# Turning the inverted softmax sums onto the output's rows: transposes in place of fp32 products with the identity

**Trace summary.** The page is one execution under the profiler, slowest core; times in us unless marked ns, Lnnn a source line. Parts: engine busy times, 40 slices in busy tenths (PEclk is TensorE's granted clock), DMA queues, the critical chain, the costliest instruction groups (busy, mean ns, idle before and its releaser), DMA issues.

```text
span 368.9 us, 5643 instructions; the slowest of 8 cores (346.1 to 368.9 us)
## 1 busy us (share of the span) xinstructions
PE 261.9 (71%) x1861; PEld 211.1 (57%) x1861; DVE 217.2 (59%) x1125; ACT 99.1 (27%) x288; POOL 26.8 (7%) x67
## 2 busy tenths in 40 slices
PE   5889999999999999989899000000035158899982
PEld 5576668888989987659778000000034116799861
DVE  0346552445323345543826689999999888554464
ACT  1347660323111156654142310000000000141460
POOL 2000000100000163001001200000000000000600
PEclk9888888888888888889999655555558555999997
DMA  7998998000000391000000000000010000000000
GB/s 190 279 330 245 343 325 230 0 0 2 0 0 2 99 300 59 0 2 3 0 2 4 5 18 9 1 1 0 4 24 12 0 0 3 0 2 1 2 1 9
DMA packets 12000, 23.10 MB, mean 63 GB/s; under 512 B 3385, under 2 KB 5569, under 8 KB 11586
## 3 DMA queue, kind: packets, MB, share of 16 engines
q1 hardware_dynamic: 11970, 22.73, 20.7%
HBM read 22.04 MB, written 0.07 MB: 60 GB/s over the span
## 4 chain that ended last, share of the span: by engine, by line
PE 54%; DVE 30%; issue 7%; DMA 3%; ACT 3%; POOL 2%; SPq 1%; POOLq 0%; DVEq 0%; ACTq 0%
PE bank L663 9%; PE bank L293 8%; PE bank L351 7%; DVE arena L1177 7%; DVE best L1173 6%; PE bank L649 5%; DVE best L1167 4%; PE bank L362 4%; DVE arena L1348 3%; PE bank L381 3%; DMA arena<-w_wq 2%; PE bank L1440 2%; PE bank L1451 2%; PE bank L400 2%; ACT probs L437 2%
## 5 line engine op out<-in xcount | busy, mean ns | idle before, releaser
L293 PE MATMUL bank<-ident 128*128 128x128 f32 x352 | 52.9, 311 | 72.1 <-DVE arena L1177 70.0
L293 PEld LDWEIGHTS bank<-ident 128*128 128x128 f32 x352 | 49.6, 223 | 73.7 <-issue 70.4
L351 PE MATMUL bank<-work 128*128 128x256 f32 (+1 forms) x160 | 36.6, 438 | 0.0
L663 PE MATMUL bank<-xnT,arena 128*128 128x256 f32 x128 | 35.2, 439 | 0.0
L1167 DVE TENSOR_TENSOR best<-arena 64x16 f32<-64x16 f32 x158 | 26.6, 169 | 8.0 <-DMA arena<-arena 2.3
L663 PEld LDWEIGHTS bank<-xnT,arena 128*128 128x128 f32 x128 | 27.7, 222 | 4.9 <-DVE work L730 0.3
L437 ACT ACTIVATE probs<-logit,nmx 128x256 f32<-128x256 f32 x48 | 24.0, 501 | 21.7 <-DVE nmx L476 12.9
L351 PEld LDWEIGHTS bank<-work 128*128 128x128 f32 (+1 forms) x160 | 25.9, 213 | 6.9 <-issue 2.6
L1177 DVE TENSOR_TENSOR_SCAN arena<-best,arena 64x17 f32<-64x17 f32 x158 | 29.3, 185 | 0.1
L362 PE MATMUL bank<-ident,probs 128*128 128x128 f32 x160 | 25.3, 303 | 2.9 <-ACT probs L437 1.7
L286 POOL TENSOR_TENSOR rstd<-ve,neghalf 128x2 f32<-128x2 f32 (+1 forms) x8 | 5.2, 648 | 294.9 <-DVE ve L277 294.9
(11 more groups left out here) (290 smaller groups left out, 403.1 us busy)
## 6 DMA issues: line engine op xcount, KB each, us to landing
arena<-w_g SPq DMA_DIRECT2D x1, 2176.0 KB, 11.5
arena<-w_u SPq DMA_DIRECT2D x1, 2176.0 KB, 18.2
arena<-w_d SPq DMA_DIRECT2D x1, 2176.0 KB, 23.1
arena<-w_w SPq DMA_DIRECT2D x1, 2048.0 KB, 18.9
arena<-w_gate SPq DMA_DIRECT2D x1, 1792.0 KB, 14.4
arena<-w_up SPq DMA_DIRECT2D x1, 1792.0 KB, 19.3
arena<-w_wk SPq DMA_DIRECT2D x1, 512.0 KB, 5.6
arena<-w_wv SPq DMA_DIRECT2D x1, 512.0 KB, 7.0
```

The source lines that it names most:

```text
L293: pe.matmul(bk[:, 0:P], ident[:, :], ident[:, :], start=True, stop=True)
L351: last = pe.matmul(scores_at[u % 4][:, n * S:(n + 1) * S], qh, kh, start=True, stop=True)
L663: last = pe.matmul(bk[n % 2][:, c * S:(c + 1) * S], wt[:, o:o + P], xnT[:, :], start=True, stop=True)
```

**Old kernel.**

| what | value |
|---|---|
| time, median of 3 runs | 354.86 us (354.83 to 354.89) |
| profiled execution, slowest core (core 4) | span 368.9 us, mean granted TensorE clock 0.778 |
| profiled execution, core 0 | span 348.4 us, clock 0.846 |
| TensorE busy (core 4) | 261.9 us, 71% of the span |
| VectorE busy (core 4) | 217.2 us, 59% |
| ScalarE busy (core 4) | 99.1 us, 27% |
| share of TensorE in the chain that ended last | 54% |
| share of VectorE in that chain | 30% |

**Computes.**

```python
# first attention
logits = jnp.einsum('bhno,bhmo->bhnm', q, k)
attn = jax.nn.softmax(logits, axis=-1)
ctx = jnp.einsum('bhnm,bhmo->bhno', attn, v)
out = jnp.einsum('bhno,hod->bnd', ctx, projection_kernel) + projection_bias
...
# second attention (rotary positions, ALiBi, mask); the last one is alike, for 128 queries of a core
attn = jax.nn.softmax(scores, axis=-1)
out = jnp.einsum('bhqk,bhkd->bhqd', attn, V)
```

**Patch.** Products with the identity become transposes. In the two attentions with head size 8, the table of inverted sums is now written twice side by side (128 columns in place of 64), so that one transpose fills all 128 partitions where two products of 64 rows stood. The table of slots by token in the routed layer is turned by a transpose too.

```diff
                         for t in range(T):
-                            last = pe.matmul(bO[c % 2][:, S + t * P:S + (t + 1) * P],
-                                             rwide[:, c % 2, t * P:(t + 1) * P], ident[:, :], start=True, stop=True)
+                            last = pe.transpose(bO[c % 2][:, S + t * P:S + (t + 1) * P],
+                                                rwide[:, c % 2, t * P:(t + 1) * P], ident[:, :])
...
                     for t in range(tq):
-                        for m in range(T):
-                            last = pe.matmul(bO[1 - z][m * 64:m * 64 + 64, S + t * P:S + (t + 1) * P],
-                                             rwide[:, z, t * 64:(t + 1) * 64], ident[:, :], start=True, stop=True)
+                        last = pe.transpose(bO[1 - z][:, S + t * P:S + (t + 1) * P],
+                                            rwide[:, z, t * P:(t + 1) * P], ident[:, :])
...
                             for i in range(2):
-                                dst = v3(rwide[:, z, t * 64 + i * 32:t * 64 + (i + 1) * 32], HS)
-                                last = dve.tensor_copy(dst, by[t][:, :, i].unsqueeze(2).to_broadcast([P, 4, HS]))
+                                dst = rwide[:, z, t * P:(t + 1) * P].rearrange("p (m i s e) -> p m i s e", m=T, i=2, e=HS)
+                                last = dve.tensor_copy(dst[:, :, i], by[t][:, :, i].unsqueeze(1).unsqueeze(3)
+                                                       .to_broadcast([P, T, 4, HS]))
...
             for t in range(T):
-                last = pe.matmul(bLN[:, 256 + t * E1:256 + (t + 1) * E1], sel[:, S + t * P:S + (t + 1) * P],
-                                 ident[0:E1, 0:E1], start=True, stop=True)
+                last = pe.transpose(bLN[:, 256 + t * E1:256 + (t + 1) * E1], sel[:, S + t * P:S + (t + 1) * P],
+                                    ident[0:E1, 0:E1])
```

**After the run.** Faster: a run takes 0.63% less time than it did.

The kernel with the change takes 0.9937 of the time of the kernel before (95% interval 0.9918 to 0.9956). Of the 354.86 us measured first that is 352.6 us, 2.2 us less (1.6 to 2.9). The plain median of its 20 executions is 367.38 us, because in 11 of them some cores ran at a mean granted clock under 0.79 and the slowest of them took over 363 us, as also happens to the kernel before (7 of 20 over 370 us); the ratio leaves such executions out.

What follows compares the result with a forecast made beforehand. The prediction took TensorE to bound the first attention. Its terms (2.7 first attention, 0.65 second, 0.15 last, 0.2 to 0.3 slot turn) were summed to 3.75 us, giving 351.2 us, range 350.3 to 353.0 us.

Steps and rivals of the forecast that it cites:

- the bound: First attention: TensorE sets the pace, busy without a gap from 35 to 40 us, with granted clock 1.00.
- the largest term of the sum: First attention: eight pairs each give back 0.38 us, one lost in a wait, so seven pairs give 2.7 us.
- the price of two transposes: First attention's turn of inverted sums: about 0.26 us, from eight transposes in 1.02 us, replacing four records at 0.64 us.
- The gain of a pair: First attention: each pair of heads gives back 0.38 us when two transposes replace four records.
- the gain of only one pair: First attention: one pair's saving, just before TensorE waits for ScalarE near 48.6 us, only lengthens that wait.
- The second attention: Two turns each give back about 0.4 us, wider broadcast copies cost 0.1 us more; together 0.65 us.
- The slot turn: Routed layer, 0.61 us on the chain: should lose about half a product's work, 0.2 to 0.3 us.
- the last attention: A 0.44 us turn becomes one transpose; the earlier turn is likely covered by a ScalarE wait, so 0.15 us.
- The strongest way to a slower kernel: ScalarE's exponentials hold first attention, wider copies cost 0.3 us per second-attention half, turns win less: about 355.7 us; slower 0.02.
- What was won early was kept to the end: Whole kernel: nothing later waits for a load still under way, so early gains should last to the end.

**Why the prediction was right and wrong.**

The prediction said 351.2 us; its terms add to 3.75 us, which would be 351.1. The change won 2.2 us by the ratio of the times (1.6 to 2.9) and 2.6 us by spans at the same clock. The direction, the place and the bound were right; the largest term of the sum, 2.7 us for the first attention, was too big.

- **The main cause of the gain: fewer records on TensorE where TensorE bounds the work.** A record is one instruction in the profile; a full fp32 product with the identity leaves two, a transpose one. In the first attention the turn of the inverted sums of each pair of heads went from four records to two, from 0.64 to 0.37 us, and the period of a pair from 3.74 to 3.47 us. The stage gave 1.6 us of the whole 2.6. That the period follows TensorE was shown: with each transpose of a turn made twice the turn and the period both grew by 0.22 us. With the products put back in the first attention alone its stage took 31.6 us again, as before the change.
- **The step that failed: the price of two transposes, 0.26 us, taken as a quarter of a row of eight that takes 1.02 us.** Two transposes take 0.37 us. A turn is a fixed part of 0.15 us and 0.11 us for each transpose, shown by the doubled transposes (0.59 us for four). The row of eight holds the fixed part once, too (0.15 and eight times 0.11 us), and the division spread it. The fixed part was inside the old 0.64 us and stayed; only the records went. The gain of a pair is 0.27, not 0.38 us. Seven pairs lose 0.8 us of the forecast by this. The fixed part isn't the wait for the inverted sums: with this wait moved ahead of the products before it, the turn still took 0.37 us. It is absent between transposes: with the transposes of the probabilities right behind the turn, the ten together took 1.26 in place of 1.39 us. Nor does going from products to transposes cost it by itself: in the second attention eight transposes right behind score products with weights of 128 by 128 take 0.87 us, 0.109 us apiece, before and after the change. The fixed part shows behind products whose weights have 64 rows or 64 or 32 columns; why is open. The Trainium skill, on the page "TensorE: Matmul & The Clock Gate", in the section on loading the stationary operand, prices a weight load by its columns; by its formula an estimate for 128 columns is 107 ns. The 0.11 us by which each further transpose lengthens the turn is close to it, but no run here shows that the load sets it.
- **A second part of the same term: a new wait.** The prediction let the gain of only one pair fall into a wait, the one for ScalarE near the end of the attention; that wait is there. There is a second: the products of the last pair wait for VectorE's multiplication. From the end of the products ahead to their own end it took 1.69 us with the old turn of 0.64 us between and takes 1.67 us now, since 0.21 us stand idle beside the shorter turn. So this pair gives 0.02 us in place of 0.27. That takes another 0.2 to 0.3 us. Both parts make 1.0 of the 1.1 us between the forecast 2.7 and the measured 1.6 us.
- **The second attention: the total right, its terms not.** 0.65 us forecast (its own terms, two turns at 0.4 less 0.1, add to 0.7), 0.6 measured. The turn at its end gave 0.22 us, less than the 0.4 us forecast, for the same reason as above, and the wider copies cost 0.06 us, also less than the 0.1 forecast. The turn in its middle gave 0.4 us (from the start of the products with the values ahead of it to the end of the score products behind it 3.07 us before, 2.67 after), but only 0.22 us of it in the turn itself; the score products behind it took 0.19 us less, which the prediction had not foreseen. That the sum came out is partly luck.
- **The slot turn and the last attention: right in size.** The turn of the slot table lost 0.32 us; 0.3 to 0.4 us less stand in its stretch and about 0.1 us more in the next, so 0.2 to 0.3 us as forecast. The last attention gave 0.1 us (0.15 forecast); its one transpose took 0.30 us in place of 0.44, where the price of 0.13 us that failed above would have saved 0.31; the 0.15 was not worked out from it.
- **The strongest way to a slower kernel didn't come about.** This was that ScalarE's exponentials hold the first attention while the wider copies cost 0.3 us in each half of the second; its 355.7 us is more than these two prices add up to (0.6 us on 354.9, 355.5). ScalarE doesn't hold the first attention: over three pairs TensorE was busy 11.23 of 11.23 us before and 10.42 of 10.42 after, ScalarE about 8.05 us both times. The transposes did not cost the clock either: the granted clock was 1.00, that is 2.4 GHz, through the whole of this stage, before on six cores and after on all eight. The same page of the Trainium skill says, in its part on the PE-mode transpose, that transposes don't count as activity for the clock in the same way; here, with transposes 10 of the 26 records of a pair in place of 8 of 28, the trace shows no fall.
- **What was won early was kept to the end**, as forecast: the stages add to 2.5 us and the spans differ by 2.6 us. It need not be so. With the first attention alone put back to products the second attention and the slot turn kept their gains, yet the spans at the same clock came out as before the change (346.8 us, where 0.9 us less was expected). A standstill of TensorE in a later layer took part of it (that stretch took 95.3 to 95.8 us in place of 95.0 to 95.2), and the rest is open.

**What to carry to other kernels.**

Price a short group of TensorE instructions as a fixed part for its start and a part for each record; a change that halves the records halves only the second. Two rows of different length give both parts; one long row divided by its count mixes them (0.128 us apiece in a row of eight here, where each further transpose cost 0.11 us). The fixed part also depends on what runs ahead: it was 0.15 us behind products whose weights fill only part of 128 by 128, and absent behind products with full ones. A transpose in place of an fp32 product with the identity saved one of two records here, 0.27 us for two turned tiles, and it counts where TensorE is the bound. When a group shrinks, look for the wait that it hid.

**What the hardware showed unexpectedly.**

- Moving the ten transposes of a pair together saved 0.13 us of TensorE's time in each pair and lengthened the pair from 3.47 to 3.95 us, since the order of the program had been hiding a chain through VectorE.
- Two kernels differ from the changed one only in the first attention, by 16 records more: in one each transpose of a turn is made twice, in the other the products are put back. In both TensorE stood still more than 120 us later, on 14 of 16 cores for 0.3 to 1.0 us, in a row of 128 small products and with no wait shown. The kernels before and after the change don't have this gap. It stands at the same place of TensorE's program on every core, its 1337th matmul record, which starts 2.3 to 2.9 us after the start of a transfer that the profile counts as instructions. With the change this record comes 2.6 us or more after it and nothing stands still. So a change of a few instructions in one layer seems to move the loading of instructions into the way of another; no run tested that.
